# A two-layer graph transformer on eight cores: the wq load on another queue, and new orders on all engines

## The chip, the cores and the metric

The kernel runs on all 8 cores of one Trainium2 chip. The batch of 64 graphs is split, so each core computes 8 graphs ("units" 0 to 7) with all the weights, and no core talks to another. The metric is device time in microseconds, that of the slowest core. Each core has TensorE (PE in the profile), VectorE (DVE), ScalarE (ACT), GpSimd (POOL) and SyncE (SP); SyncE only starts transfers and waits here.

## The reference, cut to what matters

```
x: (64, 128, 256), adj: (128, 128); all float32
h = relu(layernorm(x))                                 # no gain, no bias
hw = h @ W;  s1 = hw @ a[:256];  s2 = hw @ a[256:]
e = leaky_relu(s1[:, None] + s2[None, :], 0.2) * adj
x = x + elu(softmax(e) @ hw + beta * hw)               # layer 0, graph attention
h = relu(layernorm(x))
q, k, v = split(h @ w_qkv)                             # 8 heads of 32
o = softmax(mask(q @ k.T / sqrt(32), adj)) @ v         # layer 1, masked attention
o = o @ w_proj + b_proj
x = x + o + layernorm(o) * ln_gamma + ln_beta
```

## The kernel before

Every engine has its instruction list written out by hand as a sequence of calls of small local functions, and the engines meet only through semaphores. There is no loop over units in the lists: the order of the calls is the schedule. The tables at the top (`turns(...)`) repeat these orders, so that a wait knows what count of a semaphore means "unit 4 is done", and the `..._BANK` tables say which of the eight PSUM banks each product of a unit uses.

One unit goes through these calls. Layer 0: `layer_stats(0,u)`, `layer_moments(0,u)` on VectorE, `add_eps`, `inverse_std` on GpSimd, `centred(u)` (x minus its mean, on VectorE or GpSimd), `z_turn(0,u)` on TensorE (two 128x128 transpositions), `h_copy(u)` on ScalarE (the relu), `gat_product(u)` (h times W with the two columns W·a appended), `hw_copy(u)` on ScalarE, `s2_turn(u)`, `leaky(u)` on ScalarE, `e0_masked(u)` and `negate_max_0` on VectorE, `p0_exp(u)` on ScalarE, `inverse_0` on VectorE, `p0_scale(u)` on GpSimd or ScalarE, `p0_turn(u)`, `p0_t_copy(u)` (VectorE, adds beta on the diagonal), `att0(u)`, `h_exp(u)` on ScalarE, `elu_low(u)`, `elu_high(u)` on VectorE; the result is x1. Layer 1: `layer_stats(1,u)`, `layer_moments(1,u)`, `negate_mean`, `add_eps`, `inverse_std`, `norm(u)` (VectorE or GpSimd), `z_turn(1,u)`, `h_high(u)` on ScalarE and `h_low(u)` on VectorE, which split h in two float32r parts. From here two units make a group g: `q_product(g)`, `k_product(g)`, `v_product(g)`, each 12 matmuls of 256 columns, because a product of two split operands is three products; then copies of q, k, v out of PSUM. Then per unit: `scores(u)` (16 small matmuls into banks 0 to 3), `maxima(u,s)` on VectorE for each half s of the heads, `p_exp(u,s)` on ScalarE (four exponentials with sums), `p_turn(u,s)`, `p_t_copy(u,s)`, `inverse(u)`, `inv_spread(u)`, `inv_turn(u)`, `inv_copy(u)` (the softmax denominators, turned), `av(u)`, `normalise(u)` on VectorE, `proj(u)` (a bias product and the projection), and the end: `layer_stats(2,u)`, `layer_moments(2,u)`, `add_eps`, `inverse_std`, `centre(u)`, `residual(u)`, `scale_y(u)`, `add_residual(u)`, `store(u)`. Unit 7 ends on VectorE (`result(7)`) and ScalarE's queue, the others on GpSimd and SyncE's queue.

The weights of q, k and v, `wq` (768 KB), are split too: `wq_high(k)` on ScalarE (L693) rounds part k, `wq_low(k)` subtracts that from the original, on GpSimd (L1259) for parts 0 and 1 and on VectorE (L906) for part 2.

Transfers. SyncE's queue: x of units 0 and 1 (one transfer each, L272), x of the pairs 2/3 and 4/5 (L275), then a wait for wq, then `wp`, the bias, `ln_beta`, `ln_gamma`, then the stores. ScalarE's queue: W (L685), adj, beta, x of the pair 6/7 (L688), wq (L689). GpSimd's queue: the vector a (L1242), ahead of all of GpSimd's memsets.

TensorE's list starts with 8 matmuls on zeros (`keep_warm`, L490) and has 7 more of these between its first real products. Its waits are of two kinds: inside a function for its operand, and bare `pe.wait_ge` lines between calls that free a PSUM bank (for instance, L555 waits for the copy of q(0) before `v_product(0)`, which uses the same bank).

Of the kernel before, what the change touches and what calls it, by code (L numbers as in the profile page):

```python
# [14 lines left out]
P = 128  # L15
# [6 lines left out]
def turns(*order):  # L22
# [4 lines left out]
P0_POOL = turns(0, 2, 5, 6, 7)  # L27
P0_ACT = turns(1, 3, 4)
WQ_LOW_POOL = turns(0, 1)
WQ_LOW_DVE = turns(2)  # L30
V_ACT = turns(0, 1, 3)
V_DVE = turns(2)
Q_ACT = turns(0, 1, 2)
Q_DVE = turns(3)
K_ACT = turns(0, 2)
K_DVE = turns(1, 3)
P_T_ACT = turns((0, 1), (0, 0), (1, 0), (1, 1), (2, 1), (3, 1), (4, 0), (4, 1), (5, 1), (2, 0), (6, 0), (7, 1))
P_T_DVE = turns((3, 0), (5, 0), (6, 1), (7, 0))
INV_T_ACT = turns(3, 4, 2, 6, 7)
INV_T_DVE = turns(0, 1, 5)  # L40
POOL_RESULTS = turns(0, 1, 3, 4, 5, 2, 6)
DVE_RESULTS = turns(7)
INV_REP_POOL = turns(5, 6, 7)
INV_REP_DVE = turns(0, 1, 2, 3, 4)
GAT_PRODUCTS = turns(0, 1, 3, 2, 5, 4, 6, 7)
S2_TURNS = turns(0, 1, 3, 2, 5, 4, 6, 7)
P0_TURNS = turns(0, 1, 2, 3, 4, 5, 6, 7)
ATT0S = turns(0, 1, 2, 3, 4, 5, 6, 7)
Q_PRODUCTS = turns(0, 1, 2, 3)
K_PRODUCTS = turns(0, 1, 2, 3)  # L50
V_PRODUCTS = turns(0, 1, 2, 3)
SCORES = turns(0, 1, 2, 3, 4, 5, 7, 6)
P_TURNS = turns((0, 1), (0, 0), (1, 0), (1, 1), (2, 1), (3, 0), (3, 1), (4, 0), (4, 1), (5, 1), (5, 0), (2, 0), (6, 1), (6, 0), (7, 1), (7, 0))
INV_TURNS = turns(0, 1, 3, 4, 2, 5, 6, 7)
AVS = turns(0, 1, 3, 4, 5, 2, 6, 7)
PROJS = turns(0, 1, 3, 4, 5, 2, 6, 7)
HS = turns(0, 1, 3, 2, 4, 5, 6, 7)
HW_COPIES = turns(0, 1, 3, 2, 5, 4, 6, 7)
LEAKYS = turns(0, 1, 3, 2, 5, 4, 6, 7)
P0_EXPS = turns(0, 1, 3, 2, 5, 4, 6, 7)  # L60
H_EXPS = turns(0, 1, 2, 3, 4, 5, 6, 7)
WQ_HIGHS = turns(0, 1, 2)
H_HIGHS = turns(0, 1, 3, 2, 5, 4, 7, 6)
P_EXPS = turns((0, 1), (0, 0), (1, 0), (1, 1), (2, 1), (2, 0), (3, 0), (3, 1), (4, 0), (4, 1), (5, 0), (5, 1), (7, 0), (6, 1), (6, 0), (7, 1))
MASKED_E0 = turns(0, 1, 3, 2, 5, 6, 4, 7)
MAXIMA_0 = {0: 1, 1: 2, 2: 3, 3: 3, 4: 4, 5: 4, 6: 5, 7: 5}
INVERSES_0 = {0: 1, 1: 2, 2: 3, 3: 3, 4: 4, 5: 4, 6: 5, 7: 5}
P0_T_COPIES = turns(0, 1, 2, 3, 4, 5, 6, 7)
ELU_LOWS = turns(0, 1, 2, 3, 4, 5, 6, 7)
X1S = turns(0, 1, 2, 3, 4, 5, 6, 7)  # L70
H_LOWS = turns(0, 1, 3, 2, 5, 4, 7, 6)
MAXIMA = turns((0, 1), (0, 0), (1, 0), (1, 1), (2, 1), (2, 0), (3, 0), (3, 1), (4, 0), (4, 1), (5, 0), (5, 1), (7, 0), (7, 1), (6, 1), (6, 0))
INVERSES = turns(0, 1, 2, 3, 4, 5, 6, 7)
NORMALISED = turns(0, 1, 3, 4, 5, 2, 6, 7)
# [1351 lines left out]
```

## Time and profile before

| | |
|---|---|
| median of 2 runs | 82.09 us (81.43 and 82.76) |
| the profiled execution's own time | 81.8 us |
| its span on the slowest core (core 6) | 80.0 us |
| spans of the other cores | 78.6 to 79.3 us |
| mean granted TensorE clock of the cores | 0.982 to 1.000 |
| busy on core 6 | PE 71.6, DVE 62.9, ACT 58.1, POOL 41.0 us |

How to read it: the span is from the first to the last instruction of a core, and 1.8 us lie around it in the time. Durations of matmuls are modelled and overlap, so for TensorE the distance from one start to the next is the cost of a piece. The trace's starts are microseconds from the start of the span.

### The profile page before, as it was taken

How to read it: one execution, taken by the hardware profiler on the slowest of the kernel's cores; microseconds unless marked ns; L12 is line 12 of the kernel's file. 1: busy time of each engine (PE TensorE's matmuls, PEld its weight loads, DVE VectorE, ACT ScalarE, POOL GpSimd, SP SyncE). 2: the span in 40 equal slices, each digit the busy share in tenths (PEclk: the TensorE clock that was granted, in tenths of full speed). 3: DMA queues.
4: the chain of work that ended last, by engine and by line, in shares of the span. 5: the costliest groups of instructions: out<-in, count | busy, mean ns of one | idle time of the engine just before them, and what ended most of it. 6: DMA issues, size and time to landing. Idle time of an engine off the chain costs nothing.

```text
span 80.0 us, 2087 instructions; the slowest of 8 cores (78.6 to 80.0 us)
## 1 busy us (share of the span) xinstructions
PE 71.6 (90%) x647; PEld 57.4 (72%) x647; DVE 62.9 (79%) x301; ACT 58.1 (73%) x220; POOL 41.0 (51%) x89
## 2 busy tenths in 40 slices
PE   4996998999999598999999999999999999999600
PEld 1353876786869486989878988897978887876300
DVE  3430589688599959999969979998998998996670
ACT  0342449899991968889999998999798899942000
POOL 4747042819893189006910896030600747699860
PEclk9999999999999999999999999999999999999996
DMA  0968850574000000000000000100010001201211
GB/s 18 243 147 242 207 206 24 152 69 38 12 4 0 0 0 0 0 0 8 0 4 0 0 0 12 66 0 0 12 66 0 0 27 47 70 0 44 87 66 66
DMA packets 3553, 3.87 MB, mean 48 GB/s; under 512 B 338, under 2 KB 3286, under 8 KB 3542
## 3 DMA queue, kind: packets, MB, share of 16 engines
q1 hardware_dynamic: 2404, 2.23, 12.5%
q10 hardware_dynamic: 1106, 1.51, 6.1%
q8 instruction: 5, 0.08, 0.4%
q14 instruction: 6, 0.05, 0.2%
q0 software_dynamic: 32, 0.00, 0.0%
HBM read 2.69 MB, written 1.05 MB: 47 GB/s over the span
## 4 chain that ended last, share of the span: by engine, by line
PE 60%; ACT 9%; DMA 7%; DVE 7%; POOL 7%; issue 5%; POOLq 1%; DVEq 0%
PE bank L313 19%; DMA a_sb<-in_L_gnn_a_dram 7%; PE score L440 7%; PE bank L448 6%; PE bank L484 5%; PE bank L360 4%; PE bank L465 4%; PE bank L390 3%; PE bank L354 2%; POOL exp_h L1317 2%; ACT p L739 2%; ACT hw L729 2%; DVE wq_lo L906 2%; PE bank L476 2%; POOL exp_h L1322 2%
## 5 line engine op out<-in xcount | busy, mean ns | idle before, releaser
L771 ACT ACTIVATE p<-masked,neg_max 128x128 f32<-128x128 f32 x64 | 24.8, 392 | 1.4 <-DVE neg_max L1010 1.4
L1010 DVE CUSTOM_DVE_ANT_0 masked<-score,mask_add 128x128 f32<-128x128 f32 x64 | 14.5, 284 | 1.7 <-PE score L440 1.5
L771 ACT ACTIVATION_READ_ACCUMULATOR p<-masked,neg_max 128x1 f32 x64 | 12.2, 191 | 0.0
L1284 POOL TENSOR_TENSOR rstd<-var_eps,minus_half 128x1 f32<-128x1 f32 (+1 forms) x18 | 10.8, 602 | 0.9
L1271 POOL TENSOR_TENSOR var_eps<-moments,eps 128x1 f32<-128x1 f32 (+1 forms) x18 | 3.5, 196 | 11.4 <-DVE moments L931 11.3
L1301 POOL TENSOR_TENSOR xs<-x,lnb_m 128x512 f32<-128x512 f32 x4 | 5.2, 1302 | 8.1 <-DVE x L987 7.9
L313 PE MATMUL bank<-h_hi,wq_lo 128*128 128x256 f32 x28 | 8.4, 299 | 0.0
L484 PE MATMUL bank<-wp,inv_t 128*128 128x256 f32 x32 | 8.2, 379 | 0.0
L313 PE MATMUL bank<-h_hi,wq_hi 128*128 128x256 f32 x28 | 7.9, 281 | 0.0
L313 PE MATMUL bank<-h_lo,wq_hi 128*128 128x256 f32 x28 | 7.8, 280 | 0.0
L490 PE MATMUL bank<-warm 128*128 128x512 bf16 x15 | 6.4, 550 | 1.4 <-DVE warm L1060 1.2
L448 PE MATMUL bank<-ident,p 128*128 128x128 f32 x48 | 7.3, 277 | 0.0
L925 DVE BATCH_NORM_STATS2 stats<-xs 128x6 f32<-128x256 f32 x8 | 3.2, 421 | 4.9 <-DMA xs<-in_x_dram 4.9
L360 PE MATMUL bank<-wx,h 128*128 128x258 f32 x28 | 6.8, 380 | 0.0
L779 ACT ACTIVATE p_t<-bank 128x512 f32<-128x512 f32 x10 | 5.9, 586 | 0.5 <-PE bank L448 0.3
L448 PEld LDWEIGHTS bank<-ident,p 128*128 128x128 f32 x48 | 5.4, 141 | 1.0 <-issue 0.4
L360 PEld LDWEIGHTS bank<-wx,h 128*128 128x128 f32 x28 | 5.3, 191 | 0.8
L440 PE MATMUL score<-k,q 32*128 32x128 f32 x128 | 5.8, 296 | 0.0
L484 PEld LDWEIGHTS bank<-wp,inv_t 128*128 128x128 f32 x32 | 5.5, 190 | 0.4
L313 PEld LDWEIGHTS bank<-h_hi,wq_lo 128*128 128x128 f32 x28 | 5.3, 188 | 0.5 <-issue 0.3
L313 PE MATMUL bank<-wq_hi,h_lo 128*128 128x256 f32 x16 | 4.8, 303 | 0.8 <-ACT q L753 0.8
L440 PEld LDWEIGHTS score<-k,q 32*128 32x128 f32 x128 | 4.3, 185 | 1.6 <-issue 1.4
(127 smaller groups left out, 205.3 us busy)
## 6 DMA issues: line engine op xcount, KB each, us to landing
out_dram<-exp_h SPq DMA_DIRECT2D x7, 128.0 KB, 1.7
wq<-in_L_gnn_w_qkv_dram ACTq DMA_DIRECT2D x1, 768.0 KB, 10.1
xs<-in_x_dram SPq DMA_DIRECT2D x2, 256.0 KB, 7.7
xs<-in_x_dram SPq DMA_DIRECT2D x2, 128.0 KB, 3.0
wx<-in_L_gnn_W_dram ACTq DMA_DIRECT2D x1, 256.0 KB, 3.2
xs<-in_x_dram ACTq DMA_DIRECT2D x1, 256.0 KB, 8.7
wp<-in_L_gnn_w_proj_dram SPq DMA_DIRECT2D x1, 256.0 KB, 2.7
lnb<-in_L_gnn_ln_beta_dram SPq DMA_DIRECT2D x1, 128.0 KB, 4.5
```

Source lines behind the costliest of these rows:

```text
L313: mm = pe.matmul(dst, lhs(i, c), rhs(j, c), start=(n == 0), stop=(n == 3 * C - 1))
L360: mm = pe.matmul(bk[HW_BANK[u]][:, first:last], h[g][:, c, b * N:(b + 1) * N], wx[:, c, first:last], start=(c == 0), stop=(c == C - 1))
L440: mm = pe.matmul(bk[j][:, c * N:(c + 1) * N], q[g][rows, c, tok], k[g][rows, c, tok], start=True, stop=True)
L448: mm = pe.transpose(dst[:, i, :], p[u % NP][:, s * HC + i, :], ident[:, :])
L484: mm = pe.matmul(dst, o_t[u][:, c * N:(c + 1) * N], wp[:, c, :], start=False, stop=(c == C - 1))
L490: pe.matmul(bk[bank][:, :], warm[:, 0:P], warm[:, :], start=True, stop=True)
L771: ins = act.activation(p[u % NP][:, at, :], masked[u % 2][:, at, :], ACT.Exp, scale=-1.0, bias=neg_max[u][:, s, j, c:c + 1], accum_out=sum ...
L779: act.activation(p_t[u % NP][:, s * HC:(s + 1) * HC, :], heads(bk[PT_BANK[u, s]])[:, :, :], ACT.Copy).then_inc(p_t_act, 1)
L1010: ins = dve.tensor_tensor_reduce(masked[u % 2][:, s * HC + j * C + c, :], src[:, j, c, :], mask_add[:, :], 1.0, HIGHEST, ALU.add, ALU.min, ...
L1271: pool.tensor_tensor(var_eps[k][g][:, cols], moments[k][g][:, cols, 1], eps[:, cols], ALU.add).then_inc(eps_added[k], 1)
L1284: pool.tensor_tensor(rstd[k][g][:, cols], var_eps[k][g][:, cols], minus_half[:, cols], ALU.pow).then_inc(rstd_ready[k], 1)
L1301: pool.tensor_tensor(xs[g][:, :, :], x1[g][:, :, :], lnb_m1[:, :].unsqueeze(1).broadcast_to([P, PAIR, D]), ALU.add).then_inc(x1b_ready, 1)
```

## The change: what it does

The instructions and their shapes stay nearly as they are; where they run, and in which order, changes.

- `wq` is loaded by SyncE's queue, behind the four x transfers, instead of ScalarE's queue. The vector a is loaded by ScalarE's queue, second, instead of GpSimd's.
- `wq_low`: by its tables and lists, part 0 goes to VectorE and parts 1 and 2 to GpSimd (before: 0 and 1 on GpSimd, 2 on VectorE). Two on GpSimd and one on VectorE it stays, though a description of the change speaks of all three on GpSimd.
- GpSimd gets three bare waits: ahead of `wq_low(1)` for `elu_low(3)`, ahead of `wq_low(2)` for `norm(3)` on VectorE, and ahead of `x1_beta(0)` for `elu_low(6)`.
- Work moves between engines: `centred` on GpSimd for units 0, 1, 3, 5 (before: 1), `norm` on GpSimd for all but unit 3 (before: four units), `inv_spread` on GpSimd for all but unit 2 (before: three). VectorE copies v of three groups (before: one) and turned halves of p six times (before: four); ScalarE four `p0_scale` (before: three), ten `p_t_copy` (before: twelve), six `inv_copy` (before: five).
- All lists, wait counts and PSUM banks are new. TensorE's units of layer 1 finish as 2, 3, 0, 1, 4, 5, 6, 7 (before: 0, 1, 3, 4, 5, 2, 6, 7). `v_product(0)` and `v_product(2)` come late, among the turns of units 3 to 5. `keep_warm` has 17 matmuls instead of 15.

The diff, cut to what the prediction speaks of ("..." marks what is left out):

```
-WQ_LOW_POOL = turns(0, 1)
-WQ_LOW_DVE = turns(2)
+WQ_LOW_POOL = turns(1, 2)
+WQ_LOW_DVE = turns(0)
...
-AVS = turns(0, 1, 3, 4, 5, 2, 6, 7)
+AVS = turns(2, 3, 0, 1, 4, 5, 6, 7)
...
@@ block.sync
             load_x_pair(2)
+            sp.dma_start(wq[:, :, :], w_qkv.rearrange("(c p) f -> p c f", p=P)).then_inc(wq_loaded, 16)
 
             sp.wait_ge(wq_loaded, 16)
@@ block.scalar
             act.dma_start(wx[:, :, 0:D], gat_w.rearrange("(c p) f -> p c f", p=P)).then_inc(w_loaded, 16)
+            act.dma_start(a_sb[:, :], gat_a.rearrange("(i d) a -> i (d a)", i=2)).then_inc(a_loaded, 16)
...
-            act.dma_start(wq[:, :, :], w_qkv.rearrange("(c p) f -> p c f", p=P)).then_inc(wq_loaded, 16)
...
+            p0_exp(1)
+            wq_high(0)
+            hw_copy(3)
@@ block.tensor, the list of after: its start, from the first scores, and two later places
             keep_warm(7, 8)
             w_turn()
             pe.wait_ge(pool_const, 1)
             keep_warm(6, 2)
             z_turn(0, 0)
             a_turn()
             keep_warm(4, 2)
             z_turn(0, 1)
             pe.wait_ge(h_ready, HS[0])
             keep_warm(6, 1)
             spread_beta()
             w_times_a()
             pe.wait_ge(wa_ready, 1)
             pe.wait_ge(wa_ready, 1)
             keep_warm(5, 2)
             gat_product(0)
...
             wait_qk(0)
             pe.wait_ge(p0_t_ready, P0_T_COPIES[7])
             scores(0)
             pe.wait_ge(h_hi_ready, H_HIGHS[3])
             pe.wait_ge(h_lo_ready, H_LOWS[3])
             att0(7)
             wait_h1(1)
             k_product(1)
             q_product(1)
...
             inv_turn(5)
             pe.wait_ge(inv_t_act, INV_T_ACT[1])
             v_product(0)
             pe.wait_ge(y_ready, CENTRES[2])
             proj(3)
             av(0)
             av(1)
             wait_qk(3)
             pe.wait_ge(max_ready, MAXIMA[4, 1])
             scores(6)
...
             p_turn(4, 0)
             pe.wait_ge(inv_t_act, INV_T_ACT[4])
             v_product(2)
             pe.wait_ge(p_t_act, P_T_ACT[4, 0])
             scores(7)
...
@@ block.vector, the list of after (part)
+            p0_t_copy(1)
+            wq_low(0)
             p0_t_copy(0)
             e0_masked(3)
@@ block.gpsimd, the list of after (part)
-            pool.dma_start(a_sb[:, :], gat_a.rearrange("(i d) a -> i (d a)", i=2)).then_inc(a_loaded, 16)
...
             add_eps(0, 0)
+            centred(0)
             inverse_std(0, 0)
+            centred(1)
             add_eps(0, 1)
...
+            p0_scale(1)
+            centred(5)
+            p0_scale(0)
...
+            pool.wait_ge(elu_part, ELU_LOWS[3])
             wq_low(1)
...
+            pool.wait_ge(z_dve[1], Z_DVE[1][3])
+            wq_low(2)
...
+            pool.wait_ge(elu_part, ELU_LOWS[6])
+            x1_beta(0)
```

## Rows read from the trace of the kernel before

**Rows 1.** The page, core 6: GB/s in 40 slices of 2 us.

```profile
GB/s 18 243 147 242 207 206 24 152 69 38 12 4 0 0 0 0 0 0 8 0 4 0 0 0 12 66 0 0 12 66 0 0 27 47 70 0 44 87 66 66
```

**Rows 2.** The cores' spans and granted clocks.

```profile
core 5: 78.6 us, clock 0.989
core 6: 80.0 us, clock 0.991
```

**Rows 3.** Stretches of core 6: length, then busy us (instructions) by engine.

```profile
9.58:29.29 19.71, 18.51 (x109) 15.01 (x108) 16.07 (x68) 15.34 (x50) 10.96 (x22) 1.00 0.27 55
29.29:74.46 45.17, 44.21 (x503) 37.36 (x502) 41.36 (x218) 39.72 (x165) 22.43 (x43) 1.00 0.05 17
74.46:80.00 5.54, 1.25 (x5) 0.79 (x5) 2.48 (x7) 0.00 (x0) 2.59 (x5) 0.88 0.20 71
```

**Rows 4.** Timeline of the head, core 6: start, duration, engine, line, operation, idle before.

```profile
5.88 1.15 POOL L1289 TENSOR_SCALAR z<-xs,moments 128x256 f32<-128x256 f32 x1
...
7.22 0.29 PE L322 MATMUL bank<-ident,a_sb 2*128 2x2 f32 x2 [0.74 <-DMA a_sb<-in_L_gnn_a_dram]
...
9.58 1.91 PE L360 MATMUL bank<-wx,h 128*128 128x258 f32 x8
...
11.21 1.08 DVE L925 BATCH_NORM_STATS2 stats<-xs 128x6 f32<-128x256 f32 x3 [0.16 <-DMA xs<-in_x_dram]
...
12.91 0.37 SPq L283 DMA_DIRECT2D wp<-in_L_gnn_w_proj_dram  x1
```

**Rows 5.** DMA issues, core 6: the last number is us from issue to landing.

```profile
a_sb<-in_L_gnn_a_dram POOLq DMA_DIRECT2D x1, 2.0 KB, 5.9
```

**Rows 6.** Timeline of the middle, core 6, columns as above.

```profile
17.04 1.14 ACT L693 ACTIVATE wq_hi<-wq 128x512 fp32r<-128x512 f32 x2
...
23.39 1.37 POOL L1301 TENSOR_TENSOR xs<-x,lnb_m 128x512 f32<-128x512 f32 x1 [0.15 <-POOL lnb_m L1265]
...
23.52 1.78 DVE L906 TENSOR_TENSOR wq_lo<-wq,wq_hi 128x512 fp32r<-128x512 f32 x1
...
26.07 0.40 ACT L739 ACTIVATE p<-e,neg_max 128x128 f32<-128x128 f32 x1 [1.75 <-DVE neg_max L964]
...
27.58 0.36 PE L313 MATMUL bank<-wq_hi,h_lo 128*128 128x256 f32 x1 [0.83 <-ACT q L753]
...
29.29 0.73 PE L440 MATMUL score<-k,q 32*128 32x128 f32 x16
```

**Rows 7.** Groups by line: busy us, mean ns of one, idle before.

```profile
L981 DVE SCALAR_TENSOR_TENSOR x<-exp_h,xs 128x256 f32<-128x256 f32 x8 | 3.4, 419 | 0.6 <-ACT exp_h L749 0.5
...
L937 DVE TENSOR_SCALAR z<-xs,moments 128x256 f32<-128x256 f32 x7 | 2.4, 355 | 0.1
```

**Rows 8.** The chain that ended last, core 6: start, us on the chain, what.

```profile
36.87 0.43 PE bank L390 x2
...
40.72 0.66 PE score L440 x16
...
44.88 0.44 PE bank L448 x4
45.32 1.43 PE bank L313 x12
46.75 0.22 PE bank L476 x2
...
49.64 0.57 PE bank L465 x16
...
51.46 0.12 PE bank L481
51.58 0.86 PE bank L484 x4
```

**Rows 9.** Timeline of TensorE's end, core 6: two bias products that waited.

```profile
67.63 0.19 PEld L481 LDWEIGHTS bank<-bias_parts,pick 128*128 128x128 f32 x1 [0.38 <-DVE inv_t L1038]
...
74.46 0.19 PEld L481 LDWEIGHTS bank<-bias_parts,pick 128*128 128x128 f32 x1 [0.82 <-DVE inv_t L1038]
```

More of the change, by code:

```diff
@@ L518, in _ @@
[L518 to L532 removed]
+            gat_product(4)
+            p0_turn(1)
@@ L591, in _ @@
-            att0(7)
-            wait_qk(1)
-            pe.wait_ge(p_t_act, P_T_ACT[1, 0])
-            scores(2)
-            pe.wait_ge(o_t_ready, NORMALISED[0])
-            z_turn(1, 5)
-            z_turn(1, 4)
+            pe.wait_ge(exp_ready, H_EXPS[6])
+            pe.wait_ge(x1_ready, X1S[6])
+            z_turn(1, 4)
+            pe.wait_ge(k_act, K_ACT[1])
+            z_turn(1, 5)
+            scores(1)
+            wait_wq(2)
+            pe.wait_ge(q_act, Q_ACT[1])
+            v_product(1)
@@ new lines, in _ @@
+            pe.wait_ge(h_hi_ready, H_HIGHS[5])
+            pe.wait_ge(h_lo_ready, H_LOWS[5])
+            p_turn(0, 0)
+            p_turn(0, 1)
+            wait_qk(1)
+            pe.wait_ge(max_ready, MAXIMA[1, 1])
+            scores(2)
+            wait_h1(2)
+            q_product(2)
+            pe.wait_ge(p_t_act, P_T_ACT[0, 1])
+            p_turn(1, 0)
+            pe.wait_ge(v_dve, V_DVE[1])
+            k_product(2)
+            pe.wait_ge(p_t_dve, P_T_DVE[1, 0])
+            z_turn(1, 6)
@@ new lines, in _ @@
+            pe.wait_ge(p_t_act, P_T_ACT[0, 0])
+            z_turn(1, 7)
+            scores(3)
+            pe.wait_ge(k_dve, K_DVE[2])
+            p_turn(2, 1)
+            p_turn(1, 1)
+            wait_h1(3)
+            q_product(3)
+            pe.wait_ge(p_t_act, P_T_ACT[1, 1])
+            p_turn(2, 0)
+            inv_turn(2)
+            v_product(3)
+            pe.wait_ge(inv_t_act, INV_T_ACT[2])
+            av(2)
+            wait_qk(2)
+            pe.wait_ge(max_ready, MAXIMA[3, 0])
@@ L627, in _ @@
+            inv_turn(1)
+            av(3)
+            inv_turn(5)
+            pe.wait_ge(inv_t_act, INV_T_ACT[1])
+            v_product(0)
+            pe.wait_ge(y_ready, CENTRES[2])
+            proj(3)
+            av(0)
+            av(1)
+            wait_qk(3)
+            pe.wait_ge(max_ready, MAXIMA[4, 1])
+            scores(6)
+            pe.wait_ge(o_t_ready, NORMALISED[0])
+            proj(0)
             pe.wait_ge(o_t_ready, NORMALISED[1])
             proj(1)
-            pe.wait_ge(h_lo_ready, H_LOWS[6])
@@ L823, in _ @@
-            leaky(4)
+            p0_scale(2)
+            hw_copy(5)
+            p0_scale(3)
+            h_copy(6)
+            leaky(5)
+            h_copy(7)
+            wq_high(1)
+            h_exp(2)
+            p0_exp(4)
+            p0_exp(5)
+            h_high(1)
             hw_copy(6)
-            p0_scale(3)
+            h_exp(3)
+            p0_scale(4)
             hw_copy(7)
             h_high(0)
+            leaky(7)
             leaky(6)
-            h_high(1)
-            wq_high(2)
@@ new lines, in _ @@
+            h_low(7)
+            h_low(6)
+            p_t_copy(2, 1)
+            maxima(3, 1)
+            inverse(2)
+            inv_spread(2)
+            maxima(3, 0)
+            inverse(0)
+            v_copy(3)
+            normalise(2)
+            maxima(5, 0)
+            inv_copy(0)
+            inverse(3)
+            maxima(5, 1)
+            p_t_copy(3, 0)
+            inv_copy(3)
+            k_copy(3)
+            maxima(4, 0)
+            inverse(5)
+            residual(2)
@@ L1161, in _ @@
+            layer_stats(2, 2)
+            layer_moments(2, 2)
+            normalise(3)
+            dve.wait_ge(ln_loaded, 32)
+            centre(2)
+            maxima(4, 1)
+            layer_stats(2, 3)
+            layer_moments(2, 3)
+            normalise(0)
+            centre(3)
+            normalise(1)
+            inverse(4)
+            maxima(6, 0)
+            maxima(6, 1)
             layer_stats(2, 0)
-            elu_high(7)
             layer_moments(2, 0)
-            layer_stats(1, 7)
@@ L1226, in _ @@
-            centre(2)
-            normalise(6)
-            p_t_copy(7, 0)
             layer_stats(2, 6)
```

739 lines of the change are left out of this document (328 added, 411 removed).

## The prediction

> **What bounds the kernel now.** I read the spans of the cores first, then the busy time by stretches, the chain that ended last, and the timeline at the places where TensorE waits. The spans differ by 1.4 us between cores 5 and 6 at nearly one clock [rows 2]. On the slowest, TensorE's first graph product starts at 9.58 [rows 4], and its head waited for the vector a: 5.9 us from issue to landing on GpSimd's queue [rows 5], after which TensorE turns a at 7.22 and needs 2.36 us to the first product [rows 4]. So the head is set by a transfer and a short chain, not by work.
>
> Behind it the kernel is three long lists in lockstep. I split core 6 at three starts on TensorE: first graph product (9.58), first scores (29.29), last bias product (74.46) [rows 3, 4, 6, 9]. The stretches are 19.71, 45.17 and 5.54 us. In the middle one TensorE is busy 44.21 us, VectorE 41.36, ScalarE 39.72, GpSimd 22.43 [rows 3]. A busy TensorE is not proof, because matmuls overlap; so I price its list in pieces by the chain's rows [rows 8]: a q, k or v product 1.43, scores 0.66, four turns of p 0.44, av 0.57, a pair of transpositions 0.22 (one: 0.11), att0 0.43, projection with bias 0.98. From the first scores to the last bias product the list of before holds 9 products (12.87), 8 scores (5.28), 6 pairs and 3 single transpositions (1.65), 4 att0 (1.72), 16 turns (7.04), 8 turns of the inverses (1.76), 8 av (4.56) and 7 projections (6.86): 41.74 us. **TensorE thus bounds this stretch, with 45.17 - 41.74 = 3.43 us in which it waits.** Two of these waits stand among the rows of the end: the bias products at 67.63 and 74.46 wait for VectorE's normalise [rows 9].
>
> **The change, part by part.** I walked through the five new lists by hand: each call starts when its engine is free and its last operand is there, with durations from the rows.
>
> Head. The vector a lands on a hardware queue behind W, ahead of its need at about 6.6, and its 5.9 us [rows 5] leave the path. What is late next is unit 1: both its centre and that of unit 0 now stand on GpSimd, where one takes 1.15 us [rows 4] against 0.36 on VectorE [rows 7]. The centre of unit 1 can start at 5.9 as before, ends at 7.05, and TensorE's list puts the product W·a behind its transposition: from there a step list about as long as that from 7.22 to 9.58 follows (one turn of a less, one warm matmul more), 2.4 us. First product at 9.45; on a core whose x comes 0.5 us later, 10.0. The slowest core counts, so 10.0: **+0.4 us** against 9.58.
>
> From first product to first scores. Out of this stretch go v_product(0), 1.43, and the wait at 27.58, 0.83 [rows 6], which came from ScalarE's q copy standing behind an exponential that itself waited 1.75 us for VectorE [rows 6], because VectorE was in wq_low(2) for 1.78 us. Into it come three single transpositions (0.33), two pairs (0.44) and three att0 (1.30), before done after the scores. That gives 19.71 - 1.43 - 0.83 + 2.07 = 19.5. The walk adds 0.55 of new waits, chiefly unit 5's centre on GpSimd, which follows p0_scale(1) and holds z_turn(0,5) 0.6 us. First scores 20.05 after the first product: **+0.34 us**, with 0.64 us more of TensorE's work behind it.
>
> wq_low is told as three parts on GpSimd; the code has parts 1 and 2 there and part 0 on VectorE, so the count per engine is as before. Its price on VectorE is the one where two rows differ. It took 1.78 us from 23.52, while GpSimd's x1_beta ran from 23.39 to 24.76, and it ended 0.54 us after that [rows 6]; a VectorE operation of half the size with two SBUF inputs takes 0.42 [rows 7], so undisturbed 0.7 to 0.8. In the new lists it meets the last 0.1 us of a centre on GpSimd; I take 0.8, with 1.78 as the other end: then p0_t_copy(0) behind it is 1.0 late, and z_turn(0,6) and att0(0) on TensorE with it, of which TensorE's work in between hides about 0.6. So 0 to +0.4. The Trainium skill, "SBUF — State Buffer", section "Who interferes with whom", calls the shared pair of ports an exclusive lock that a VectorE operation with two SBUF inputs and a GpSimd operation reading SBUF take in turn; the 0.54 us agrees, and by it the price is a full GpSimd operation on each collision, which is against a change that gives GpSimd more work. The three new GpSimd waits keep wq_low(1), wq_low(2) and x1_beta off VectorE's two-input steps; they cost nothing as long as GpSimd has slack (22.43 of 45.17 busy [rows 3]): the z of unit 6, queued behind them, is ready by 41 and wanted at 41.5. If that cover is gone, z_turn(1,6) stalls TensorE.
>
> Transfers. Before, wq had landed by 12.91 [rows 4]. The x of pairs 4/5 and 6/7 came at 11.2 [rows 4]. By 8.0 the core had received 2 x (18+243+147+242) = 1300 KB [rows 1], and all of x, W and adj is 1376 KB, so wq's bytes overtook x. Behind x on SyncE's queue, wq no longer does, and x could be there at 8.4. Nothing of before used it that early, so the gain is no term; but the new list needs it: VectorE's centre of unit 2 stands behind the statistics of units 6, 5 and 4. wq itself can land at 12.9 as before, as the bytes are the same. wp, bias, ln_beta and ln_gamma keep their place behind wq on SyncE; the first of them is read at about 30. ScalarE issues five loads as before. GpSimd without the load starts its memsets sooner, hidden by the x it then waits for.
>
> From first scores to last bias product. TensorE's new list has 10 products, 8 scores, 4 pairs, one att0 and the rest as before: 14.30 + 5.28 + 0.88 + 0.43 + 7.04 + 1.76 + 4.56 + 6.86 = 41.11. The two late v products are filler, 1.43 each, where TensorE would wait for exponentials. ScalarE loses from this stretch three h_exp, two turned copies and one PSUM copy. In the walk TensorE waits 1.94 us in all (0.1 for x1 of unit 6, 0.2 for the turns of unit 1, 0.3 for av(3), small ones at 61 and 69, 0.7 ahead of proj(7)), against 3.43. A walk drops handovers, so I take 2.14: 43.25 instead of 45.17, **-1.92 us**. Bounds: 0.9 and 3.43 of waiting. The last stretch keeps its chain, 5.54.
>
> Sum: 80.0 [rows 2] + 0.4 + 0.34 - 1.92 = 78.8 us of span; with the 1.8 us that lie around the profiled execution's span (81.8 in time), **80.6 us**. The profiled execution is 0.3 under the median of 82.09, so this is 1.8% under the median.
>
> **The rivals.**
> - *The waits move on* (0.17). VectorE has 41.36 of 45.17 us busy and also gains copies (two v, two turned halves, 0.7 each); if its order leaves TensorE with 3.43 us of waiting, 80.0 + 0.4 + 0.34 - 0.63 = 80.1 and 81.9 us: no change. For it: both waits of rows 9 end with VectorE. Against: it loses four spreads and all norms but one.
> - *TensorE nearly without gaps* (0.20). First product at 9.5 and 1.0 us of waiting: 78.8 - 0.5 - 1.1 = 77.2, 79.0 us. For it: core 5 shows how much a head is worth [rows 2].
> - *The load moves, x does not come sooner* (0.08): the change would not do what it seems to. The statistics then run 11.2 to 12.3 [rows 4], the centre of unit 2 ends at 12.65 instead of 12.1, and z_turn(0,2) holds TensorE 0.5 us: 81.1 us. The Trainium skill, "DMA: Bandwidth & Descriptors", section "Issuing engines are not separate DMA queues", says that transfers from every queue interleave on the same 16 engines and that issuing from several saves issue time only; by that rule alone this is the case. The 1300 KB of rows 1 speak against.
> - *wq late, the slower case* (0.10). wq_high(0) stood at 17.04 [rows 6], 4.1 us behind the landing at 12.91 [rows 4]; now it stands ahead of hw_copy(3) in ScalarE's list, at about 14.25 in the walk, 1.3 us behind it. Each microsecond that wq lands after 14.25 holds all that follows on ScalarE. From 15.45 on the gain is lost; at 16.85 the time is 83.2 us. For it: wq is now last behind four x transfers. Against: the queues moved 206 GB/s until 12 us [rows 1].
>
> **How the numbers follow.** Forecast 0.45 at 80.6, own range 79.8 to 81.5; the rivals as given. The range 79.2 to 82.7 leaves out the lower half of the second rival and most of the last. A measurement of this kernel can tell about 2%, which is 80.45 and 83.73. Faster by more: all of the second rival and under half of the forecast, 0.41. Slower by more: half of the late-wq case and a tail of the first rival, 0.09. Within: 0.50.
>
> **What would show it.** First graph product between 9.4 and 10.0, limited by GpSimd's centre of unit 1 and no longer by a; first scores about 20 us later; VectorE's wq_low under 1 us; x statistics without waits after 9; from first scores to last bias product near 43.2. Wrong if wq_high(0) waits for its load, if that last stretch stays at 45, or if one GpSimd centre or norm holds TensorE over 1 us.

## The result and the profile after

The changed kernel takes 83.66 us in the median (83.43 to 83.96), the kernel before 81.95 beside it (81.43 to 84.26). The ratio is 1.0225, with a 95% interval of 1.0195 to 1.0254: the change makes the kernel slower, by about 2%, and the time lies outside the predicted range. (Here and below, disturbed runs are left out of the ratios but not of the medians.) The profiled execution took 83.39 us, 1.8 around a span of 81.6. First its cores, then two lines of the page (40 slices of the span of core 4; PEclk in tenths of full speed), to be held against [rows 1, 2]:

```profile
core 0: 80.1 us, clock 0.991
...
core 3: 79.9 us, clock 0.983
core 4: 81.6 us, clock 0.978
core 5: 81.5 us, clock 0.977
core 6: 81.3 us, clock 0.978
core 7: 80.5 us, clock 0.996
```

```profile
PEclk9999857999999999999999999999999999999999
...
GB/s 7 256 190 239 280 90 79 82 96 1 12 0 4 0 0 0 0 4 0 0 8 0 0 0 12 0 0 0 4 72 0 0 0 129 72 0 68 64 64 64
```

In this execution cores 2, 4, 5 and 6 end 81.3 to 81.6, the other four 79.9 to 80.5. The slow four have the lower mean clock, and the page shows where it was lost: in the fifth to seventh slice of 2 us, from 8 to 14 us, the clock is 8, 5 and 7 tenths. In all eleven timed runs one to five cores, not always the same, have this mark (a mean clock of 0.965 to 0.979 and a span of 81.2 or more). The metric is the slowest core, so the mark sets every time.

The same three stretches as in [rows 3] (first graph product, first scores, last bias product), core 4:

```profile
10.31:32.01 21.70, 20.84 (x108) 16.26 (x108) 16.26 (x73) 17.30 (x57) 13.41 (x25) 0.93 0.17 33
32.01:76.05 44.04, 43.25 (x502) 37.35 (x501) 39.90 (x203) 36.25 (x155) 25.15 (x48) 1.00 0.05 17
76.05:81.60 5.55, 1.25 (x5) 0.80 (x5) 2.58 (x7) 0.00 (x0) 2.58 (x5) 0.99 0.20 71
```

Against the forecast of 10.0, 20.05, 43.25 and 5.54 the core has 10.31, 21.70, 44.04 and 5.55. Of the 2.8 us between 78.8 and 81.6, 1.65 lie between first product and first scores, 0.79 in the middle, 0.31 in the head. The first stretch is the one that lost clock: 0.93, against 1.00 and 0.99.

What TensorE does there, core 4 (timeline, columns as in [rows 4]):

```profile
7.91 0.38 PE L347 MATMUL bank<-beta_row,ones_row 1*128 1x1 f32 x2
8.21 1.05 PE L340 MATMUL bank<-a_t,w_t 128*128 128x2 f32 x8
9.62 0.90 PE L491 MATMUL bank<-warm 128*128 128x512 bf16 x2 [0.35 <-ACT wx L703]
10.31 3.33 PE L361 MATMUL bank<-wx,h 128*128 128x258 f32 x8
```

And the same places on core 0, which kept its clock:

```profile
9.78 0.59 PE L491 MATMUL bank<-warm 128*128 128x512 bf16 x2 [0.35 <-ACT wx L703]
10.21 1.91 PE L361 MATMUL bank<-wx,h 128*128 128x258 f32 x8
```

Both cores run the same list at nearly the same time. From 7.9 to 9.6 TensorE has only matmuls of one and two columns and then waits for the copy of W·a. On core 4 the two warming matmuls behind that already take 0.90 us for 0.59, and the first two graph products 3.33 for 1.91. The granted clock of core 4, from 9 us on, microsecond by microsecond (length, busy us by engine, then the clock in the third column from the end):

```profile
9.00:10.00 1.00, 0.65 (x5) 0.42 (x5) 0.52 (x3) 0.17 (x1) 0.36 (x2) 0.89 0.87 280
10.00:11.00 1.00, 1.00 (x4) 0.82 (x3) 0.00 (x0) 0.00 (x0) 1.00 (x2) 0.50 0.46 181
11.00:12.00 1.00, 1.00 (x3) 0.75 (x3) 0.25 (x1) 0.00 (x0) 0.64 (x1) 0.50 0.12 45
12.00:13.00 1.00, 1.00 (x4) 0.77 (x3) 1.00 (x5) 0.48 (x1) 0.00 (x0) 0.50 0.00 0
```

0.50 is the lower of the two levels, 1.2 GHz instead of 2.4. The kernel before shows 1.00 in all these slices on every core of its profiled execution.

One more thing stands out, on VectorE of core 4:

```profile
11.75 1.08 DVE L920 BATCH_NORM_STATS2 stats<-xs 128x6 f32<-128x256 f32 x3 [2.19 <-DMA xs<-in_x_dram]
```

These are the statistics of units 6, 5 and 4, and they wait for unit 6 (1.15 to 2.44 us over the cores). They start at 10.86 to 12.10. The row at 11.21 of the kernel before [rows 4] cannot be set against these, because there unit 4 comes first; but by the lists of DMA issues the pair 6/7 took 8.3 to 9.4 us from issue to landing over the cores, against 7.1 to 8.7 before. It did not come sooner but later.

### The profile page after: what moved, and what is told of

Same layout as the page of the kernel before. It is cut to its first block, busy times and chain, and to the rows that moved or that the text cites. A ratio compares the mean times of both kernels' runs of the same rounds, so it can differ in the third digit from the quotient of the medians.

```text
span 81.6 us, 2091 instructions; the slowest of 8 cores (79.9 to 81.6 us)
## 1 busy us (share of the span) xinstructions
PE 74.1 (91%) x648; PEld 59.3 (73%) x649; DVE 62.2 (76%) x294; ACT 56.4 (69%) x218; POOL 47.1 (58%) x97
## 4 chain that ended last, share of the span: by engine, by line
PE 82%; POOL 6%; DVE 3%; issue 3%; ACT 1%; POOLq 1%; DVEq 0%
PE bank L314 22%; PE bank L491 8%; PE bank L449 7%; PE score L441 6%; PE bank L485 6%; PE bank L361 5%; PE bank L466 5%; PE bank L391 5%; PE bank L355 3%; PE bank L477 3%; PE score L449 2%; PE score L361 2%; POOL exp_h L1309 2%; POOL p L1298 2%; POOL z L1276 1%
## 5 line engine op out<-in xcount | busy, mean ns | idle before, releaser
L1271 POOL TENSOR_TENSOR rstd<-var_eps,minus_half 128x1 f32<-128x1 f32 (+1 forms) x18 | 10.9, 606 | 1.0
L1293 POOL COPY inv_rep<-inv_sum 128x256 f32<-128x256 f32 x7 | 3.0, 435 | 12.1 <-DVE inv_sum L1017 12.1
L1258 POOL TENSOR_TENSOR var_eps<-moments,eps 128x1 f32<-128x1 f32 (+1 forms) x18 | 3.7, 204 | 10.9 <-DVE moments L926 10.9
L314 PE MATMUL bank<-h_hi,wq_lo 128*128 128x256 f32 x32 | 9.6, 300 | 0.0
L314 PE MATMUL bank<-h_hi,wq_hi 128*128 128x256 f32 x32 | 9.0, 282 | 0.0
L314 PE MATMUL bank<-h_lo,wq_hi 128*128 128x256 f32 x32 | 9.0, 281 | 0.0
L491 PE MATMUL bank<-warm 128*128 128x512 bf16 x16 | 6.9, 559 | 1.6 <-DVE warm L1055 1.2
L314 PEld LDWEIGHTS bank<-h_hi,wq_lo 128*128 128x128 f32 x32 | 6.0, 189 | 0.5 <-issue 0.3
L314 PEld LDWEIGHTS bank<-h_lo,wq_hi 128*128 128x128 f32 x32 | 6.1, 189 | 0.0
L314 PEld LDWEIGHTS bank<-h_hi,wq_hi 128*128 128x128 f32 x32 | 6.0, 188 | 0.0
L1309 POOL TENSOR_TENSOR exp_h<-exp_h,z 128x256 f32<-128x256 f32 x7 | 5.0, 727 | 0.6 <-DVE z L1045 0.5
```

The lines of the kernel that those rows point to most:

```text
L314: mm = pe.matmul(dst, lhs(i, c), rhs(j, c), start=(n == 0), stop=(n == 3 * C - 1))
L491: pe.matmul(bk[bank][:, :], warm[:, 0:P], warm[:, :], start=True, stop=True)
L1271: pool.tensor_tensor(rstd[k][g][:, cols], var_eps[k][g][:, cols], minus_half[:, cols], ALU.pow).then_inc(rstd_ready[k], 1)
L1309: pool.tensor_tensor(y[u][:, :], y[u][:, :], res[u][:, :], ALU.add).then_inc(pool_out_ready, 1)
```

## The experiments

My theory: **the head costs the time**, by two things that feed each other: thin work (matmuls of a few columns) on TensorE with a fall of the clock behind it, and a late pair x 6/7 that the new order of the statistics puts ahead of units 5 and 4. The rival: the new order of the layers itself costs it (more work on GpSimd, its waits, copies moved to VectorE), whatever the clock does.

**Warming matmuls in the thin stretch.**

```
+            keep_warm(2, 1)
             w_times_a()
+            keep_warm(2, 2)
             pe.wait_ge(wa_ready, 1)
             pe.wait_ge(wa_ready, 1)
-            keep_warm(5, 2)
             gat_product(0)
```

> The changed kernel with three warming matmuls put into the thin stretch ahead of the first graph product (one between the product with beta and w times a, two ahead of the wait for the copy of wa, where the changed kernel has two behind it). Theory A (the granted clock fell to 0.50 at 10 to 13 us on four of eight cores because TensorE did only matmuls of one or two columns and then waited, from 7.9 to 9.6 us): no core falls below 1.00 there, the first two graph products take 1.91 us on every core instead of 3.15 to 3.33, the first product still starts at 10.0 to 10.4, and the slowest core ends 0.9 to 1.4 us sooner, a time of 82.2 to 82.8. Rival (the new order of layer 1 costs the time whatever the clock does, or the clock falls for another reason): 83.4 to 83.9 as the changed kernel, some cores still at a mean granted clock of 0.978.

Measured: 84.39 us (84.14 to 84.63), ratio to the kernel before 1.033 (1.024 to 1.042). No core falls before 14 us any more, and first products take 1.98 on all eight. But on core 7 the pair x 6/7 came later still, and the fall came behind that wait (timeline, then the clock as above):

```profile
14.55 0.69 PE L355 MATMUL bank<-ident,z 128*128 128x128 f32 x2 [2.49 <-DVE z L933]
...
15.67 2.50 PE L361 MATMUL bank<-wx,h 128*128 128x258 f32 x6
```

```profile
13.00:14.00 1.00, 0.00 (x0) 0.00 (x0) 0.84 (x3) 0.00 (x0) 0.00 (x0) 1.00 0.24 13
14.00:15.00 1.00, 0.45 (x2) 0.45 (x3) 0.96 (x6) 0.00 (x0) 0.19 (x1) 0.67 0.70 238
15.00:16.00 1.00, 1.00 (x6) 0.93 (x5) 0.71 (x5) 0.51 (x2) 0.69 (x1) 0.50 0.45 19
```

The centre of unit 2 (L933) stands in VectorE's list behind the statistics of unit 6. So the mechanism of the expectation is right for the first place and its time is wrong: there is a second place, which costs that core the wait and then the fall (23.48 us from first product to first scores, 20.25 to 20.86 on the others). In each of the four runs one core carries the mark, instead of up to five. The Trainium skill, "TensorE: Matmul & The Clock Gate", section "HAM oscillation — how this bites in real kernels", describes such a second case, a wait for a transfer after which the next matmuls start cold. Its waits are longer, but this trace agrees in kind: 2.49 us of waiting, then 0.50, with TensorE waiting for VectorE and VectorE for the transfer. The first case differs from that picture: at 7.9 to 9.6 us no wait was longer than 0.35, and the clock fell all the same.

**The head in the order of the kernel before** (a turned first, W·a between the turns of units 0 and 1, one warming matmul).

```
             w_turn()
+            keep_warm(6, 2)
+            a_turn()
             pe.wait_ge(pool_const, 1)
-            keep_warm(6, 2)
+            keep_warm(4, 1)
             z_turn(0, 0)
-            a_turn()
-            keep_warm(4, 2)
+            w_times_a()
             z_turn(0, 1)
             pe.wait_ge(h_ready, HS[0])
-            keep_warm(6, 1)
             spread_beta()
-            w_times_a()
...
-            keep_warm(5, 2)
+            keep_warm(2, 1)
             gat_product(0)
@@ block.scalar
+            a_copy()
             h_copy(0)
-            a_copy()
+            wa_copy()
             h_copy(1)
-            wa_copy()
```

> The changed kernel with the head of TensorE's and ScalarE's lists in the order of the kernel before (a turned first, w times a between the turns of units 0 and 1, one warming matmul behind the wait for wa). Theory A: w times a runs while GpSimd centres unit 1, so the first product starts at 8.8 to 9.5 instead of 10.1 to 10.5; the thin stretch is broken up by two turns of 128 columns, so the clock stays at 1.00 on every core; the pair x 6/7 then still sets the next products (its statistics at 10.9 to 12.1, products 2.2 us later, at 13.1 to 14.3), so that the slowest core ends at 80.2 to 80.9 and the time is 82.0 to 82.7. Rival (the head does not matter, since the pair x 6/7 or the layer's own chain sets the scores): the first product sooner, the first scores where the changed kernel's undisturbed cores have them or later, 82.9 to 83.6.

Measured: 83.65 us (82.05 to 83.89), above the 82.0 to 82.7 of theory A. First products at 8.38 to 9.13, sooner than expected, and no fall at 10. But that only lengthens the wait for the pair (statistics of unit 6 at 10.75 to 12.13), and on cores 2, 3, 5 and 6 the clock fell behind that, at 13 to 18 us. Core 2, where a wait for GpSimd's centre of unit 3 stands ahead of the one for unit 2:

```profile
11.65 0.44 PE L355 MATMUL bank<-ident,z 128*128 128x128 f32 x2 [0.55 <-POOL z L1275]
13.00 0.44 PE L355 MATMUL bank<-ident,z 128*128 128x128 f32 x2 [0.91 <-DVE z L931]
...
13.85 3.56 PE L361 MATMUL bank<-wx,h 128*128 128x258 f32 x8
```

"1.00 on every core" was wrong. One run of the four, with no core marked, took 82.05.

**The pair x 6/7 on SyncE's queue, ahead of wq.**

```
@@ block.sync
+            load_x_pair(3)
             sp.dma_start(wq[:, :, :], ...
@@ block.scalar
-            act.dma_start(xs[3][:, :, :], ...
```

> The changed kernel with the last pair of x (units 6, 7) moved from ScalarE's queue to SyncE's, ahead of wq. Theory A: wq's rows take turns with this pair's rows on the other queue, so with both on one queue the pair lands 0.8 to 1.5 us sooner (statistics of unit 6 at 9.6 to 10.6 instead of 10.9 to 12.1) and the third to fifth products start at 12.3 to 13.0 on cores at the full clock (13.1 to 14.1 in the changed kernel); cores whose clock falls still need 14.3 to 14.6, so the time moves by less than 0.5: 83.1 to 83.7. Rival (the pair is late because of what is ahead of it on ScalarE's queue, a_sb and wx, or because of the total of bytes): statistics of unit 6 at 10.9 to 12.1 as now, or later.

Measured: 83.67 us, ratio 1.024 (1.015 to 1.033): as expected no better, and as expected the pair comes sooner. The statistics of unit 6 start at 9.51 to 10.72, and on the cores with a full clock the next products follow the first by 2.85 us (2.89 to 4.01 in the changed kernel). The thin stretch is still there, and cores 1 and 6 still fell at 10 to 14 us. The transfers, from the list of DMA issues (last number: us from issue to landing), core 5: the pair 6/7 of the changed kernel, and of this one the median of all three pairs, since one row holds them:

```profile
xs<-in_x_dram ACTq DMA_DIRECT2D x1, 256.0 KB, 9.3
```

```profile
xs<-in_x_dram SPq DMA_DIRECT2D x3, 256.0 KB, 7.7
```

**One thing of the change on the kernel before: a on ScalarE's queue.**

```
@@ block.scalar
             act.dma_start(wx[:, :, 0:D], ...
+            act.dma_start(a_sb[:, :], ...
@@ block.gpsimd
-            pool.dma_start(a_sb[:, :], ...
```

> The kernel before with one thing of the change alone: the load of a_sb moved from GpSimd's queue to ScalarE's, second. In the kernel before its landing sets the first graph product (8.22 to 9.58 us over the cores), and from there every core runs alike. Theory A: it lands by 5.5 us, the product starts at 8.2 to 8.7 on all cores, the slowest core ends 0.9 to 1.3 us sooner: a time of 80.7 to 81.2. Rival (something else on the slow core is as late, or the pair x 6/7 moved back by one place on the queue takes the gain): 81.6 to 82.2.

Measured: 81.38 us (81.12 to 81.82), ratio 0.998 (0.9945 to 1.0006). The first product starts at 8.12 to 8.88 on seven cores, but at 9.25 on core 1, where the next landing, that of beta, held TensorE 0.35 us behind other late starts. That is 0.2 us short of what was expected at the least, and cannot be told from no change. It also shows that a ahead of the pair on ScalarE's queue does not make the pair late: it took 7.3 to 7.9 us from issue to landing (7.1 to 8.7 in the kernel before), and the statistics of units 4 to 6 start at 9.52 to 10.80.

**One thing of the change on the kernel before: wq on SyncE's queue.**

```
@@ block.sync
             load_x_pair(2)
+            sp.dma_start(wq[:, :, :], ...
@@ block.scalar
-            act.dma_start(wq[:, :, :], ...
```

> The kernel before with one thing of the change alone: wq issued at the end of SyncE's list of loads instead of on ScalarE's queue behind the pair x 6/7. Theory A: wq then moves beside that pair, which lands 0.5 to 1.5 us later (statistics of units 4 to 6, three together, at 10.5 to 12 instead of 10.07 to 11.21), the next work of VectorE behind them is late by 0 to 0.8 us and TensorE waits more often in the head, so 82.0 to 83.0 and here and there a core whose clock falls. Rival (the transfer is as good on either queue, and the late statistics of the changed kernel come from a_sb ahead of the pair or from the statistics' order): 81.4 to 82.0, statistics as in the kernel before.

Measured: 83.84 us (81.43 to 85.16), a median that says little. This run, the next two and the first of the version that beats both shared a chip on which one core or another often came out long; in 10 of 15 runs of the kernel before as well (82.99 us or more). In the profile here it is core 6, which got W late and started its first product at 11.87; more on this below. The one of the four runs without a long core took 81.43. On three of the other seven cores (0, 2, 7) unit 6 now waits 0.18 to 0.61 us for its x, at 10.9 to 11.8; on four it does not. The half that shows in the trace is: wq on the other queue delays the pair on some cores, up to 9.4 us from issue to landing (core 0; 7.6 before), and on core 0 the first scores then come 20.21 behind the first product instead of 19.71. That the time suffers from this alone is not shown. The Trainium skill, "DMA: Bandwidth & Descriptors", section "Queues, rings and completion order", says that each DMA engine takes turns between the queues that have work; the landings agree: 8.3 to 9.4 us beside wq in the changed kernel, 7.1 to 8.7 ahead of wq on one queue in the kernel before.

**Two mended at a time.** First the warming matmuls with the pair on SyncE's queue (the first and the third edit above), then the warming matmuls with VectorE's statistics in the order 5, 4, 6:

```
-            layer_stats(0, 6)
             layer_stats(0, 5)
             layer_stats(0, 4)
             centred(2)
             layer_moments(0, 4, 5)
             centred(4)
+            layer_stats(0, 6)
```

> The changed kernel with the warming matmuls in the thin stretch ahead of the first product, and the pair x 6/7 on SyncE's queue ahead of wq; the head's order and VectorE's order stay. Theory A (two places where the clock falls: the thin stretch at 8 to 10 us, and the wait for the late pair at 12 to 14): no core under 1.00 between 8 and 18 us, first product 9.6 to 10.3, next products 2.9 later, first scores 30.0 to 30.5, spans 79.5 to 80.3, a time of 81.4 to 82.1, some 1.8 below the changed kernel. Rival (the clock falls for another reason, as of the power drawn by the eight cores together): some core at 0.978 still, 83.2 to 84.

> The changed kernel with the warming matmuls in the thin stretch, and VectorE's statistics in the order 5, 4, 6 with unit 6 behind the centring of units 2 and 4; the pair x 6/7 stays on ScalarE's queue beside wq. Theory A (the pair is late, but units 2 and 4 need not wait for it; only the order makes them): statistics of units 5 and 4 at 9.3 to 10.2 on all cores, next products 2.9 behind the first, at 12.5 to 13.3, no core under 1.00, first scores 30.0 to 30.6, 81.4 to 82.2. Rival (the late pair holds VectorE anyway: the statistics of unit 6, and e behind them, come at 11 to 13, and TensorE waits there instead): first scores 30.6 to 31.5 on the cores where the pair lands after 11.5, 82.3 to 83.3.

Measured: 83.3 us (81.97 to 83.95), ratio 1.012 (0.979 to 1.045), and 83.43 (83.21 to 86.83), ratio 1.0215 (1.0166 to 1.0265): both above what theory A said, and the second no better than the changed kernel. In their traces no core is under 1.00 between 8 and 18 us. Each has one long core with a mean clock of 0.999 or 1.000 and a late first product. Core 7 of the second one, and the same places on core 2:

```profile
5.44 1.12 PE L332 MATMUL bank<-ident,wx 128*128 128x128 f32 x4 [0.67 <-DMA wx<-in_L_gnn_W_dram]
...
8.07 1.03 PE L491 MATMUL bank<-warm 128*128 128x512 bf16 x2
...
11.68 1.11 PE L361 MATMUL bank<-wx,h 128*128 128x258 f32 x4
```

```profile
6.19 0.61 PE L491 MATMUL bank<-warm 128*128 128x512 bf16 x2
...
9.71 1.98 PE L361 MATMUL bank<-wx,h 128*128 128x258 f32 x8
```

W explains only part of it. Core 7 starts the turns of W 0.88 us behind core 2 (4.56 there) and the first product 1.97 behind. In between two of its warming matmuls take 1.03 us instead of 0.61, and a single one at 9.32 takes 0.63 instead of 0.38; one that ran at a granted clock of 0.50, in the run with the thin stretch below, took 0.58. So TensorE seems to run at its lower level there still, although the profile's clock column reads 1.00; that is argued from the durations.

On the other seven cores of the second the next products follow 2.92 us behind the first and the first scores stand at 30.0 to 30.6, as theory A said, also where unit 6 is late. For the falls behind 8 us these two decide, for the time they do not; so all three were mended together on another chip.

**All three mended, nothing else** (the warming matmuls, the pair's queue and the statistics' order, as above).

> The changed kernel with its three suspected faults of the head mended and nothing else: warming matmuls in the thin stretch, the pair x 6/7 on SyncE's queue ahead of wq, statistics in the order 5, 4, 6. Theory A: no core under 1.00 between 8 and 18 us, first product 9.7 to 10.3, next products 2.9 later, first scores 29.8 to 30.6, slowest core 80.0 to 80.4, a time of 81.6 to 82.2, no difference from the kernel before: the mended change is worth about nothing, since the head's longer list takes what the order behind it gives. Rival (the order behind the head is worth the 1.6 us that were forecast, once the clock is kept): 80.3 to 81.0.

Measured: 82.02 us (81.72 to 85.73), ratio 1.004 (1.001 to 1.007). First products at 9.34 to 10.16, the next ones 2.93 later, first scores 29.7 to 30.5, spans 79.2 to 80.1, no core under 1.00 between 8 and 18 us. With the faults of its head mended, the changed kernel is within 0.4% of the kernel before. So these faults are most of the 2.25%, and what is left of the change comes to about nothing in the time: 44.0 us instead of 45.15 in the middle, but a first product at 9.3 to 10.2 instead of 8.2 to 9.6, and 20.3 to 20.4 from there to the first scores instead of 19.7. The rival of this run (80.3 to 81.0) is out.

**The thin stretch put into the kernel before.**

```
-            w_times_a()
             pe.wait_ge(h_ready, HS[0])
             z_turn(0, 1)
             spread_beta()
+            w_times_a()
             pe.wait_ge(wa_ready, 1)
@@ block.scalar
             h_copy(0)
-            wa_copy()
             h_copy(1)
+            wa_copy()
```

> The kernel before with one thing of the change's head alone: w times a (eight matmuls of two columns) moved behind the turn of unit 1 and the product with beta, so that the thin matmuls and the wait for the copy of wa stand together (ScalarE's copy of h of unit 1 ahead of that of wa). Theory A: the first product starts 0.8 to 1.3 us later (9.4 to 10.0), and the granted clock falls to 0.50 behind it on some cores, as in the changed kernel; a time of 82.8 to 84.0. Rival (the fall has to do with the changed order of the layer, not with the thin stretch): no core under 1.00 between 8 and 18 us, and 82.5 to 82.9 from the later product alone.

Measured: 84.87 us (84.16 to 85.81), more than the 82.8 to 84.0 of theory A: first products start at 9.01 to 10.32 where 10.0 was the latest expected, and in two of the four runs a core went down to a mean clock of 0.944 to 0.959 (spans of 83.1 to 84.0). In the profile five of eight cores fell. Core 6 (timeline, then the clock):

```profile
7.69 0.38 PE L346 MATMUL bank<-beta_row,ones_row 1*128 1x1 f32 x2
8.00 1.05 PE L339 MATMUL bank<-a_t,w_t 128*128 128x2 f32 x8
9.41 0.58 PE L490 MATMUL bank<-warm 128*128 128x512 bf16 x1 [0.35 <-ACT wx L706]
9.79 3.20 PE L360 MATMUL bank<-wx,h 128*128 128x258 f32 x8
```

```profile
9.00:10.00 1.00, 0.65 (x3) 0.54 (x3) 0.96 (x5) 0.17 (x1) 0.83 (x2) 0.50 0.77 291
10.00:11.00 1.00, 1.00 (x3) 0.79 (x3) 0.69 (x3) 0.00 (x0) 0.06 (x1) 0.50 0.49 200
```

Here everything is the kernel before except the place of eight matmuls of two columns and of the copy behind them, and the clock falls as in the changed kernel. With the mended versions, where it does not, this is shown from both sides. The thin matmuls and the wait were always moved or filled together, so which of the two it takes is not shown.

**The three GpSimd waits taken out of the changed kernel.**

```
-            pool.wait_ge(elu_part, ELU_LOWS[3])
             wq_low(1)
...
-            pool.wait_ge(z_dve[1], Z_DVE[1][3])
             wq_low(2)
...
-            pool.wait_ge(elu_part, ELU_LOWS[6])
             x1_beta(0)
```

> The changed kernel without its three extra waits on GpSimd (ahead of wq_low 1, wq_low 2 and x1_beta 0). Theory A (GpSimd has slack; the waits only keep its two-input steps off VectorE's): from first scores to last bias product 43.9 to 44.3 us, as 44.0 with the waits, first product to first scores 20.1 to 20.9 on cores at the full clock, a time of 83.3 to 84.2 with clocks falling as in the changed kernel. Rival (the waits delay GpSimd and hold the norms of TensorE's next units, so that they cost part of the 0.8 us by which the middle stretch missed the forecast): 43.2 to 43.7 from first scores to last bias product.

Measured: 83.47 us, ratio 1.023 (1.015 to 1.030); from first scores to last bias product 43.99 to 44.06 over the cores, as with them. By these two runs the waits neither cost nor save anything; the shortfall of the middle is not theirs.

**A version that beats both.** The head of the kernel before, the pair on SyncE's queue and the statistics in the order 5, 4, 6 (three edits shown above), together:

> The changed kernel with three edits at once: the head in the order of the kernel before, the pair x 6/7 on SyncE's queue ahead of wq, and VectorE's statistics in the order 5, 4, 6 with those of unit 6 behind the centring of units 2 and 4. Theory A (what the changed kernel lost lies in the head: thin work, a late pair of x, waits on it and the fall of the clock that follows; its layer-1 order is worth the 1.1 us between first scores and last bias product, 44.0 for 45.15): first product at 8.4 to 9.2, the next products 2.9 to 3.3 later (11.6 to 12.4), no core under 1.00 between 8 and 18 us, first scores at 28.6 to 29.6, last bias product 44.0 later, spans 78.3 to 79.2, a time of 80.0 to 80.9, faster than both kernels. Rival (a stretch of the new order behind the head has its own limit, so that scores stay at 30.1 to 30.5): 81.8 to 82.3.

Measured: 81.99 us (81.52 to 85.4) beside 83.03 for the kernel before on the chip with the long cores, ratio 1.003 (0.999 to 1.008), and not the 80.0 to 80.9 of theory A. First products at 8.23 to 9.36 and no fall, but the next ones 3.47 behind, and the scores 21.0. What holds TensorE now is a centre that the change had moved to GpSimd, core 2:

```profile
10.80 0.66 PE L356 MATMUL bank<-ident,z 128*128 128x128 f32 x4 [0.55 <-POOL z L1275]
```

GpSimd takes 1.15 us for it where VectorE takes 0.35, which is hidden behind a first product at 10.3 and not behind one at 8.2. So this version again, with the centres of units 3 and 5 on VectorE and the statistics of units 6 and 7 behind e of units 0 and 1:

```
-Z_POOL = [turns(0, 1, 3, 5),
+Z_POOL = [turns(0, 1),
-Z_DVE = [turns(2, 4, 6, 7),
+Z_DVE = [turns(3, 2, 4, 5, 6, 7),
@@ block.vector
             layer_moments(0, 2, 3)
+            centred(3)
+            centred(2)
...
             centred(4)
-            layer_stats(0, 6)
-            layer_stats(0, 7)
+            centred(5)
...
             negate_max_0(1)
+            layer_stats(0, 6)
+            layer_stats(0, 7)
@@ block.gpsimd
-            centred(3)
...
-            centred(5)
```

> The changed kernel with the head in the order of the kernel before, the pair x 6/7 on SyncE's queue, statistics in the order 5, 4, 6 (these three together gave first products at 8.2 to 9.4 but scores a fixed 21.0 behind them), and now the centres of units 3 and 5 on VectorE (0.35 us each) instead of GpSimd (1.15). Theory A (GpSimd's two centres hold TensorE 0.55 and 0.41 us there, and p0_scale of unit 0 behind the second): next products 2.9 instead of 3.47 behind the first, first scores 20.0 to 20.4 behind the first product (28.4 to 29.6), slowest core 78.4 to 79.2, a time of 80.2 to 81.0, 1% under the kernel before. Rival (VectorE is then the late one: e of units 0 and 1 behind two more centres): first scores 20.8 to 21.2 behind, 81.4 to 82.0.

Measured: **80.47 us** (80.33 to 80.63), ratio 0.986 (0.982 to 0.990), and spans of 77.7 to 78.5. Core 2, the stretches of [rows 3]:

```profile
8.96:28.97 20.01, 19.49 (x109) 15.28 (x107) 17.86 (x80) 17.41 (x57) 11.33 (x24) 1.00 0.37 56
28.97:72.97 44.00, 43.27 (x502) 37.38 (x501) 39.90 (x203) 36.23 (x155) 25.04 (x48) 1.00 0.05 17
72.97:78.50 5.53, 1.25 (x5) 0.79 (x5) 2.59 (x7) 0.00 (x0) 2.58 (x5) 0.97 0.20 71
```

First scores 20.0 behind the first product, as expected; "2.9 to the next products" missed (3.49), since TensorE now waits for the third centre, on VectorE:

```profile
12.18 0.44 PE L356 MATMUL score<-ident,z 128*128 128x128 f32 x2 [0.42 <-DVE z L931]
```

It is 1.4% under the kernel before, and nearly the span that was forecast for the change (78.8).

## Why the prediction was wrong, point by point

- **First product to first scores, +0.34: the step that failed.** On the four cores with a full clock it measured 20.09 to 20.67 (forecast 20.05), on the others 21.48 to 21.70, which is up to 1.99 more than before where +0.34 was told. Every term there is a duration at 2.4 GHz. No term and no rival asks what TensorE does while it waits, though the new head puts W·a, beta and the wait for the copy side by side. The price is in the rows: two products at 3.33 instead of 1.91, 1.4 us, on the core that counts. None of the three signs that were to show it wrong came (wq_high(0) without a wait, 44.04 in the middle, no GpSimd centre over 0.75): the failure lay outside all of them.
- **Transfers: failed.** "x could be there at 8.4" was argued from bytes, and the row at 11.21 that it read as the landing of both pairs begins with unit 4 and shows only the pair 4/5. The bytes did come sooner (280 GB/s in the fifth slice, 207 in [rows 1]), but the pair, now on another queue beside wq, landed later. The third rival named a wait for z_turn(0,2) and priced it at 0.5; on the cores with a full clock it measured 0 to 1.2 (next products 2.89 to 4.01 behind the first), and it had 0.08.
- **Head, +0.4: size nearly right, reason mostly not.** 10.13 to 10.45 against 10.0. The centre of unit 1 on GpSimd held TensorE on cores 1, 3 and 7 (0.36 to 0.75); on core 4 its own list did: 2.99 us from z_turn(0,1) to the product, not 2.4, with two warming matmuls behind a wait of 0.35. The forecast had 9.45 for most cores and 10.0 for one whose x is late; the new list is late on every core, and 10.0 came out near by luck.
- **First scores to last bias product, -1.92: right in sign, too large.** It gave -1.13, within its own bounds: waiting came to 2.93 and not 2.14 by the same list of 41.11. The allowance of 0.2 for handovers was too small: the first matmul of nine of its products takes 0.20 to 0.31 from start to start, the others 0.12, which alone is 0.9; without it the waits are 2.04, and the walk had 1.94. The kernel before has the same in eight products, 0.7 of its 3.43. This is argued from the timelines and was not tried; that the GpSimd waits are not the cause was.
- **wq_low on VectorE, 0.8:** 0.68 measured. The collision was paid by the other side, and the price came out of TensorE's wait for unit 0 (core 4):

```profile
17.79 0.68 DVE L901 TENSOR_TENSOR wq_lo<-wq,wq_hi 128x512 fp32r<-128x512 f32 x1
17.93 0.79 POOL L1298 TENSOR_SCALAR p<-p,inv_sum 128x128 f32<-128x128 f32 x1
...
18.86 0.30 PE L387 MATMUL bank<-ident,p 128*128 128x128 f32 x1 [0.32 <-POOL p L1298]
```

  GpSimd's p0_scale took 0.45 for unit 1 with VectorE apart from it, 0.79 here.
- **wq late, the slower rival: wrong in mechanism.** wq_high(0) ran at 15.98 without a wait. It named 83.2, near the 83.66 measured, but nothing of its chain happened: that nearness is luck. The slower side had 0.09 because it held only this transfer and a tail of the first rival.
- **Waits move on, and nearly gapless:** neither. VectorE's share of the middle fell a little (39.90 of 44.04 us, from 41.36 of 45.17), the tail was 5.55 as told.

## What to carry to other kernels

Price a new order of TensorE not only by its work but by how thin that work is: where matmuls of a few columns and a wait stand together, put wide filler among them, and look at the clock of every core, since one core is enough, and at the durations where the clock column reads 1.00. A transfer that must come first belongs on the same queue ahead of the large one, not on another queue beside it. And when a head gets shorter, look again at the slow engine that its length used to hide.

## What the runs showed of the hardware that was not expected

The granted clock fell behind 1.7 us of matmuls of one and two columns with one wait of 0.35 us, and stayed at 0.50 for some 3 us. Identical lists at the same times fell on some cores and not on others: four of eight in the profiled execution of the changed kernel, five of eight with the thin stretch in the kernel before, and in other runs other cores. What decides between the cores is open. When the clock first rose in the head may have a part: in the changed kernel's profile the four that fell are those on which it rose during or just behind the two warming matmuls at 5.4 to 5.7 (0.88 to 1.06 us for the pair, 0.38 to 0.43 for the turn behind). It had risen sooner on cores 1, 3 and 7 (0.59 to 0.68 for the pair) and later on core 0 (0.63 for the turn). No run tries this, and with the pair of x on SyncE's queue a core with an early rise fell too (core 1, 0.59).

The kernel before has the mark now and then too, one core, once two, at a mean clock of 0.971 to 0.977 and a span of 81.1 to 81.2 in four of 17 runs beside the last experiments (spans and mean clocks alone, no traces); the version with a on ScalarE's queue had none in ten.
